# Delta scan of an audio tower: one-hot matmuls and indirect DMA as two ways of moving token rows to expert slots

## The chip, the cores and the metric

One Trainium2 chip, of which the kernel uses one core. The metric is the device time of one execution in microseconds. Engines: TensorE (PE, with weight loads as PEld), VectorE (DVE), ScalarE (ACT), GpSimd (POOL) and SyncE (SP). Instructions of an engine run in the order in which they were written; engines meet only at semaphores. DMAs are put on their way by SP, or, where each row has an index of its own, by GpSimd (DMA_INDIRECT).

## What is computed

The kernel is a four-layer tower over 16 sequences of 250 tokens with 128 features. The edit concerns the feed-forward part of the second layer, a gated delta rule with four experts, of which each token takes two:

```python
def _forward(h, Wq, Wgate, Wk, Wv, Wb, Wa, A_log, dt_bias, Wg, o_norm_weight, Wo):
    ...
    rw, sel = jax.lax.top_k(scores, TOPK)           # E = 4, TOPK = 2, H = 8, DK = DV = 64
    ...
    beta_e = beta[None] * m[..., None]              # m: which expert holds which token
    g_e = jnp.where(m[..., None], g[None], 0.0)
    def step(S, x):
        qt, kt, vt, bt, gt = x
        S = S * jnp.exp(gt)[..., None, None]
        kv = jnp.einsum('bhk,ebhkv->ebhv', kt, S)
        delta = (vt[None] - kv) * bt[..., None]
        S = S + kt[None, :, :, :, None] * delta[..., None, :]
        ot = jnp.einsum('bhk,ebhkv->ebhv', qt * scale, S)
        return (S, ot)
    _, o = jax.lax.scan(step, S0, xs)
    core = jnp.einsum('ble,eblhv->blhv', w_full, o)
    ...
    return core.reshape(Bs, Ls, VDIM) @ Wo
```

A token that an expert doesn't hold leaves its state alone. So the 2 x 250 kept (token, expert) pairs of a sequence can be sorted by expert and run as one row of slots, with a reset of the state where an expert begins.

## The kernel before

Every sequence has 512 slots, 8 tiles (`NCH`) of 64 (`CH`). Two sequences go together as a pair `m`, one on partitions 0 to 63 and one on 64 to 127, so the scan is 8 pairs (`PAIRS`) of 8 tiles `c`, 64 tiles `n = 8m + c`. `stage_delta_routing` (L2554) works out slots and weights for all tokens, `stage_delta_scan` (L2679) does the scan, `stage_delta_out` (L3520) the gate, the norm and the last projection from what the scan stored in DRAM (`kept`).

The scan's order is written out by hand, for each engine a function `tile(m, c)`. In tile `n`, TensorE reads the state (`from_state`), solves (`solve`), updates the state (`to_state`) and makes the output (`result`), and between these it prepares tile n+1: transposes (`turn`), inner products (`dots`), and the inverse of a 64 x 64 triangular matrix for each of 16 heads, by six doubling steps (`level` 1 to 6). It projects q, k and v for tile n+3 (`fill`) and makes decay sums for n+2 (`sums`, `decays`). VectorE and ScalarE move each level's results from PSUM to SBUF. GpSimd has masks and elementwise products: `fade`, `squares`, `first_factor`, `select`, `spread`.

Token rows get to slots by matmuls with one-hot matrices, and back again:

- GpSimd's `one_hot` (L3225 to L3230) builds for four blocks of 125 tokens a 125 x 512 matrix `ohw` with the routing weight at the token's slots, in tiles 2, 3 and 4 for the next pair. VectorE's `one_hot` (L3335) makes the 0/1 matrix `oh` at the end of tile 4.
- TensorE's `gather` (L2793) multiplies the normalised rows `xn` by `oh`, and `rates` (L2805) the betas and decays, after tile 4. ScalarE's `copy_x` stores `xT`; VectorE's `rates` stores `bgs`, and `rate` copies a tile of it to `bg` (L3351).
- TensorE's `turn_weights` (L2817) transposes `ohw`, half of it after tile 7 and half after tile 1; ScalarE's `copy_weights` stores it.
- TensorE's `tokens` (L2827) multiplies the outputs `o` by it, 16 matmuls of 512 columns at a time, after tiles 5, 6, 0 and 1. ScalarE (`first_half`) and VectorE (`second_half`) add the halves in `part_o`, VectorE squares and reduces them to `energy` (L3442, L3443), and SP stores them.
- `sums` makes decay sums and their exponentials `es` for every tile by three small matmuls and one Exp on ScalarE.

## Time and profile before

| | us |
|---|---|
| median of 3 runs | 5041.52 (5026.76 to 5058.08) |
| profiled execution, time | 5042.01 |
| its span, first to last instruction | 5040.3 |
| PE, DVE, ACT, POOL busy over the span | 3834.1, 2369.7, 1774.4, 1112.4 |
| mean granted TensorE clock | 0.861 |

Busy time and rows below come from the profiled execution; times of rows are us from the start of the span. A busy engine is not necessarily the one that others wait for.

### The profile page before, as it was taken

The numbers are of one execution on the slowest core, as the hardware profiler recorded it, in microseconds if no ns is written. First come the engines' busy times: TensorE is split into PE (matmuls) and PEld (weight loads), VectorE is DVE, ScalarE is ACT, GpSimd is POOL, SyncE is SP. The second block draws the span as 40 slices with busy tenths as digits, with TensorE's granted clock in tenths as the row PEclk, the third lists the DMA queues.
The fourth block names the chain that finished last, engine by engine and source line by source line (L and its number), as shares of the span: only waits on it lengthen the run. The fifth ranks groups of instructions, "written<-read, shape, count | busy, mean of one in ns | idle before, by whom it ended". The sixth has DMA issues, their size and how long they took to land. (4 is left out here: it accounts for less than half of the span.)

```text
span 5040.3 us, 147499 instructions
## 1 busy us (share of the span) xinstructions
PE 3834.1 (76%) x61716; PEld 2853.7 (57%) x61716; DVE 2369.7 (47%) x5852; ACT 1774.4 (35%) x3250; POOL 1112.4 (22%) x1093
## 2 busy tenths in 40 slices
PE   6403479838889888889898997788579997879626
PEld 5302445527666766666666674566457774545425
DVE  5550334345555555555555564455611115755622
ACT  1101125414444444444444442333233332324312
POOL 0015210024434334343434230000000001111034
PEclk6556669959999999999999998899879996978859
DMA  1212200000000000000000002112010000000034
GB/s 53 53 47 51 49 1 1 1 7 4 4 12 4 12 4 12 4 12 4 12 4 12 8 8 78 61 73 81 22 34 0 0 0 5 1 5 1 7 83 147
DMA packets 98898, 122.77 MB, mean 24 GB/s; under 512 B 13425, under 2 KB 77691, under 8 KB 98299
## 3 DMA queue, kind: packets, MB, share of 16 engines
q1 hardware_dynamic: 84347, 88.00, 6.3%
q0 software_dynamic: 13952, 25.97, 1.7%
q8 instruction: 475, 7.78, 0.6%
q14 instruction: 124, 1.02, 0.1%
HBM read 82.36 MB, written 31.47 MB: 23 GB/s over the span
## 5 line engine op out<-in xcount | busy, mean ns | idle before, releaser
L2936 PE MATMUL d_pB<-d_lev 64*64 64x64 f32 x4096 | 295.4, 221 | 8.9 <-issue 8.8
L2939 PE MATMUL d_pB<-d_lev,ident 64*64 64x64 f32 x4096 | 292.6, 219 | 2.7 <-issue 2.7
L3394 DVE TENSOR_TENSOR d_lev<-d_pA,d_lev 128x384 f32<-128x384 f32 x384 | 210.7, 555 | 155.7 <-PE d_pA L2924 154.8
L2203 POOL MEMSET a_zeros<- 128x512 f32 x2 | 1.1, 525 | 1233.9 <-POOLq L178 1233.9
L632 ACT ACTIVATE f2e_hid<-f2e_pH,f2e_b 128x500 f32<-128x500 f32 x256 | 173.5, 678 | 269.4 <-PE f2e_pH L605 268.3
L3155 ACT ACTIVATE d_lev<-d_pB 128x384 f32<-128x384 f32 x384 | 182.2, 487 | 234.6 <-PE d_pB L2939 234.1
L2924 PE MATMUL d_pA<-d_lev 64*64 64x128 f32 x3072 | 250.3, 273 | 18.6 <-issue 18.6
L2916 PEld LDWEIGHTS d_pA<-d_lev 64*64 64x64 f32 x4096 | 170.5, 133 | 153.2 <-issue 150.7
L595 PEld LDWEIGHTS f2e_pY<-f2e_w,f2e_hid 128*125 128x125 f32 x2048 | 231.7, 188 | 23.1 <-issue 22.1
L2916 PE MATMUL d_pA<-d_lev 64*64 64x64 f32 x4096 | 236.2, 231 | 9.5 <-issue 6.7
L605 PE MATMUL f2e_pH<-f_xT,f2e_w 128*128 x512 | 227.0, 586 | 19.1 <-DMA f2e_w<-in_L_ffn_w 19.1
L2933 PE MATMUL d_pB<-d_lev 64*64 64x64 f32 x3072 | 236.1, 227 | 4.1 <-issue 3.8
L595 PE MATMUL f2e_pY<-f2e_w,f2e_hid 128*125 128x128 f32 x2048 | 233.6, 273 | 0.0
L2919 PE MATMUL d_pB<-d_lev 64*64 64x64 f32 x4096 | 223.7, 226 | 2.7 <-issue 2.6
L651 DVE SCALAR_TENSOR_TENSOR f2e_acc<-f2e_pY,f2e_cg,f2e_acc 125x128 f32<-125x128 f32 x256 | 72.1, 344 | 316.8 <-PE f2e_pY L595 316.8
L2936 PEld LDWEIGHTS d_pB<-d_lev 64*64 64x64 f32 x4096 | 211.2, 136 | 10.5 <-issue 10.5
L3247 POOL TENSOR_TENSOR d_lev<-d_eye,d_bmT 128x256 f32<-128x256 f32 x128 | 90.8, 731 | 569.8 <-DVE d_bmT L3372 569.8
L2939 PEld LDWEIGHTS d_pB<-d_lev,ident 64*64 64x64 f32 x4096 | 212.8, 136 | 5.3 <-issue 4.3
L1836 PE MATMUL a_pT<-a_qa,a_kT 17*125 17x250 f32 x1024 | 160.3, 431 | 64.6 <-DVE a_mxs L2047 48.0
L2924 PEld LDWEIGHTS d_pA<-d_lev 64*64 64x64 f32 x3072 | 170.5, 135 | 23.7 <-issue 23.7
L1843 PE MATMUL a_pS<-a_kT,a_qT 16*125 16x250 f32 x1024 | 166.7, 447 | 0.0
L2919 PEld LDWEIGHTS d_pB<-d_lev 64*64 64x64 f32 x4096 | 164.3, 134 | 3.9 <-issue 3.9
(661 smaller groups left out, 10640.5 us busy)
## 6 DMA issues: line engine op xcount, KB each, us to landing
a_kT<-in_L_attn_k SPq DMA_DIRECT2D x16, 900.0 KB, 4.6
a_vT<-in_L_attn_v SPq DMA_DIRECT2D x16, 900.0 KB, 6.3
k_kept<-d_part_o SPq DMA_DIRECT2D x32, 250.0 KB
o_kept<-k_kept SPq DMA_DIRECT2D x16, 448.0 KB
tok_xT<-in_xT SPq DMA_DIRECT2D x16, 375.0 KB
f_rows<-f_outbox SPq DMA_DIRECT2D x12, 448.0 KB
f_outbox<-f0g_blank SPq DMA_DIRECT2D x2, 1980.0 KB
f_inbox<-f3g_blank SPq DMA_DIRECT2D x1, 2925.0 KB, 19.2
```

The source lines that it names most:

```text
L595: mm = nc.tensor.matmul(pY[e % 2][0:P, t * D:(t + 1) * D], hid[e % 2][:, c, t * P:(t + 1) * P], w2s[:, e, c, :], start=c == 0, stop=c == H ...
L605: nc.tensor.matmul(pH[c][:, 0:N], w1s[:, e, c * 128:(c + 1) * 128], ff.xT[:, bass.ds(g * N, N)], start=True, stop=True).then_inc(h_there, 1)
L632: nc.scalar.activation(hid[e % 2][:, c, :], pH[c][:, 0:N], gelu, bias=b1s[:, e, c:c + 1]).then_inc(gelu_done, 1)
L1843: ms = nc.tensor.matmul(self.two_banks(self.pS)[:, a, t, :], self.qT[(b + 1) % 3][r, g, t * P:(t + 1) * P], self.kT[(b + 1) % 3][r, g, :], ...
L2916: nc.tensor.matmul(near[half(r), 0, j, :], stay[half(r), T, j, :], stay[half(r), A, j, :], start=True, stop=True)
L2919: nc.tensor.matmul(far[half(1 - r), 0, j, :], swap[half(r), T, j, :], swap[half(r), A, j, :], start=True, stop=True)
L2924: mm = nc.tensor.matmul(near[half(r), 1:3, j, :], stay[half(r), A, j, :], stay[half(r), T:X_ + 1:X_ - T, j, :], start=True, stop=True)
L2933: nc.tensor.matmul(far[half(1 - r), 1, j, :], swap[half(r), A, j, :], swap[half(r), T, j, :], start=True, stop=True)
L2936: nc.tensor.matmul(far[half(1 - r), 2, j, :], swap[half(r), A, j, :], swap[half(r), X_, j, :], start=True, stop=False)
L2939: mm = nc.tensor.matmul(far[half(1 - r), 2, j, :], core.ident[half(r), half(r)], swap[half(r), X_, j, :], start=False, stop=True)
L3155: nc.scalar.activation(swap[:, A:X_ + 1:T - A], far, ACT.Copy).then_inc(S["swap_ready"], 1)
L3394: nc.vector.tensor_tensor(stay[:, A:X_ + 1:T - A], near, before[:, X_ - 2:X_ + 1], ALU.add).then_inc(S["stay_ready"], 1)
```

## The change

- Between layers: a DRAM tensor `inbox` with a row for each slot (8192) and one for each (token, choice), and a tensor `planes` with two rows of 512 for each token and one for each slot (class `Mail`). An inbox row holds the normalised row, the beta and decay, the destination row in `planes`, and the weight: 146 numbers.
- `stage_capacity_slots`, an earlier stage: GpSimd fills a 128 x 64 x 146 tile with zeros and default destinations, SP stores it to `inbox` and waits.
- `stage_l1_project`, an earlier stage: SP issues, behind its four loads, two DMAs that clear the 8000 token rows of `planes` from a zero tile.
- `stage_delta_routing`: 24 more steps on VectorE work out the slot's row (`r.to`) and the `meta` numbers.
- In the scan VectorE normalises into `rows` (two copies, the second by ScalarE's `second_rows`), GpSimd scatters them by 8 indirect DMAs for each pair (`scatter_rows`, tile 3), SP loads half a pair of slots at a time (`load`), and TensorE transposes them (`turn_x`, after tiles 0 and 4). VectorE's `rates` now reads the loaded rows, for four tiles at a time.
- Each tile's output is weighted by VectorE's `result` and scattered by one indirect DMA (`scatter_result`) to `planes`. SP loads both planes (`fetch`), GpSimd adds them and squares (`join`, tiles 4 to 7 of the next pair), VectorE reduces (`energies`), SP stores (`store`).
- Decay sums and their Exp are made for four tiles at once, in tiles 1 and 5. VectorE's `visible` multiplies the decay by the weight.
- Gone are `one_hot` on both engines, `gather`, the matmuls of `rates`, `turn_weights`, `copy_weights`, `tokens`, `first_half`, `second_half`, `rate`. GpSimd's loop over pairs is written out, and VectorE's first pair.

```diff
@@ stage_capacity_slots
+            def _(sp):
+                sp.wait_ge(blank_made, 2)
+                sp.dma_start(mail.inbox[0:SLOT_ROWS].rearrange("(p j) d -> p j d", p=128), blank[:]).then_inc(blank_sent, 16)
+                sp.wait_ge(blank_sent, 16)
...
+                nc.gpsimd.memset(blank[:], 0.0).then_inc(blank_made, 1)
@@ stage_l1_project
+                sp.dma_start(mail.planes[0:whole * 128].rearrange("(j p) n -> p j n", p=128),
+                             core.zero[:].unsqueeze(1).to_broadcast([128, whole, HW_])).then_inc(mail.planes_cleared, 16)
@@ stage_delta_routing
+                for c in range(1, NCH):
+                    step(nc.vector.tensor_scalar(key[:, :, 0:2], slot2[:], float(c * CH), float(CH), ALU.is_ge, ALU.mult))
+                    step(nc.vector.tensor_tensor(at[:], at[:], key[:, :, 0:2], ALU.add))
...
+                for k in range(2):
+                    step(nc.vector.tensor_copy(r.meta[:, :, k, 0:2 * H], bg[:]))
@@ stage_delta_scan, SP
+                def load(m, u):
+                    q = 2 * m + u
+                    sp.wait_ge(S["put"], 16 * 4 * TB * (m + 1))
+                    if m:
+                        sp.wait_ge(S["xT_there"], q - 1)
+                        sp.wait_ge(S["rates_ready"], q - 1)
+                    sp.dma_start(got[u][:], mail.inbox[q * HALF * 128:(q + 1) * HALF * 128].rearrange("(j p) d -> p j d", p=128)
+                                 ).then_inc(S[f"got_in{u}"], 16)
...
+                for m in range(2):
+                    for u in range(2):
+                        load(m, u)
                 for m in range(PAIRS):
-                    for t in range(TB):
-                        store(m, t)
+                    fetch(m)
+                    if m + 2 < PAIRS:
+                        load(m + 2, 0)
+                        load(m + 2, 1)
+                    store(m)
@@ TensorE
+                def turn_x(m, u):
+                    pe.wait_ge(S[f"got_in{u}"], 16 * m + 16)
+                    for i in range(HALF):
+                        mm = nc.tensor.transpose(pA[0][:, i * 128:(i + 1) * 128], got[u][:, i, 0:D], core.ident[:])
+                    mm.then_inc(S["xT_there"], 1)
...
-                    if c < 2 and not (isinstance(m, int) and m == 0):
-                        tokens(m - 1, 1, c, pA)
-                    if c == 1:
-                        pe.wait_ge(S["qkv_ready"], fills_by(n + 4))
-                        turn_weights(m, 1)
+                    if c == 0:
+                        turn_x(m, 1)
                     if c == 4 and following:
-                        gather(m + 1)
-                        rates(m + 1, n)
-                    if c in (5, 6):
-                        tokens(m, 0, c - 5, pA)
-                    if c == 7 and following:
-                        turn_weights(m + 1, 0)
+                        turn_x(m + 1, 0)
@@ ScalarE, tile
-                    if exists(n + 2):
-                        sums(n + 2, (c + 2) % 4)
+                    if c == 1:
+                        sums(m, 1)
+                    if c == 5 and following:
+                        sums(m + 1, 0)
@@ GpSimd
+                def scatter_rows(m, i):
+                    pool.wait_ge(S["rows_ready"], 5 * m + 5)
+                    pool.wait_ge(S["copied"], m + 1)
+                    for k in range(2):
+                        nc.gpsimd.indirect_dma_start(
+                            mail.inbox, bass.IndirectOffsetOnAxis(r.to[:, 2 * TB * m + i, k:k + 1], 0), rows[:, i, k, :], None
+                        ).then_inc(S["put"], 16)
+
+                def scatter_result(n):
+                    pool.wait_ge(S["o_ready"], n + 1)
+                    ...
+                    nc.gpsimd.indirect_dma_start(mail.planes, bass.IndirectOffsetOnAxis(dest[:, n % NCH, 0:1], 0),
+                                                 o[:, n % 4, :], None).then_inc(S[f"sent{n % 4}"], 16)
+
+                def join(m, i):
+                    pool.wait_ge(S["plane_in"], 16 * 2 * len(WIDTHS) * (m + 1))
+                    whole = plane[:, i, 0, :]
+                    nc.gpsimd.tensor_tensor(whole, whole, plane[:, i, 1, :], ALU.add).then_inc(S["summed"], 1)
+                    ...
+                    nc.gpsimd.tensor_tensor(square[:, i], heads, heads, ALU.mult).then_inc(S["squared"], 1)
...
                 def tile(m, c):
                     n = m * NCH + c
-                    fade(n, c % 4)
+                    fade(n)
+                    if n:
+                        scatter_result(n - 1)
...
+                    if m + 1 < PAIRS and c == 3:
+                        for i in range(2 * TB):
+                            scatter_rows(m + 1, i)
+                    if m and c >= HALF:
+                        join(m - 1, c - HALF)
@@ VectorE, result
-                    nc.vector.tensor_tensor(o[:, c, :].rearrange("p (n e) -> p n e", n=H), qs[:], eight(pC[1]), ALU.add
-                                            ).then_inc(S["o_ready"], 1)
+                    if not (isinstance(n, int) and n < 4):
+                        dve.wait_ge(S[f"sent{c % 4}"], 16 * (2 * m + c // 4))
+                    nc.vector.scalar_tensor_tensor(o[:, c % 4, :].rearrange("p (n e) -> p n e", n=H), eight(pC[1]), weight[:, c, :],
+                                                   qs[:], ALU.mult, ALU.add).then_inc(S["o_ready"], 1)
@@ VectorE, end of tile
-                        if lv == 4 and exists(n + 3):
-                            rate(n + 3, (c + 3) % NCH, m + (1 if c >= 5 else 0))
-                    following = exists((m + 1) * NCH)
-                    if c < 2 and not (isinstance(m, int) and m == 0):
-                        second_half(m - 1, c, pA, step)
-                    if c == 4 and following:
-                        one_hot(m + 1)
-                        rates(m + 1)
+                    if c == 0:
+                        rates(m, 1)
+                    if c == 1:
+                        visible(m, 1)
+                    if c == 4 and following:
+                        rates(m + 1, 0)
+                    if c == 5 and following:
+                        visible(m + 1, 0)
+                    if c == 1 and not (isinstance(m, int) and m < 2):
+                        energies(m - 2, 3)
+                    if c > 4 and not (isinstance(m, int) and m < 1):
+                        energies(m - 1, c - 5)
```

## Rows read from the trace of the kernel before

**Rows 1.** Windows, pair 3 and a load: us, busy, PEclk, DMA share, GB/s.
```profile
1894.00:2140.00 246.00, 215.84 (x5888) 167.68 (x5886) 132.95 (x291) 113.52 (x210) 95.66 (x85) 0.97 0.03 8
...
3083.00:3100.00 17.00, 8.09 (x19) 3.99 (x20) 6.99 (x11) 3.41 (x7) 0.00 (x0) 0.60 0.99 246
```

**Rows 2.** Timeline, VectorE: outputs of pair 3 (start us, us, line, out<-in).
```profile
1894.53 0.69 DVE L3430 TENSOR_TENSOR d_o<-d_qs,d_pC 128x512 f32<-128x512 f32 x1 [2.94 <-PE d_pC L2975]
...
1927.55 0.69 DVE L3430 TENSOR_TENSOR d_o<-d_qs,d_pC 128x512 f32<-128x512 f32 x1 [3.18 <-PE d_pC L2975]
...
1966.08 0.69 DVE L3430 TENSOR_TENSOR d_o<-d_qs,d_pC 128x512 f32<-128x512 f32 x1 [2.95 <-PE d_pC L2975]
...
1992.01 0.69 DVE L3430 TENSOR_TENSOR d_o<-d_qs,d_pC 128x512 f32<-128x512 f32 x1 [1.93 <-PE d_pC L2975]
...
2017.39 0.69 DVE L3430 TENSOR_TENSOR d_o<-d_qs,d_pC 128x512 f32<-128x512 f32 x1 [2.95 <-PE d_pC L2975]
...
2057.36 0.69 DVE L3430 TENSOR_TENSOR d_o<-d_qs,d_pC 128x512 f32<-128x512 f32 x1 [4.87 <-PE d_pC L2975]
...
2140.52 0.69 DVE L3430 TENSOR_TENSOR d_o<-d_qs,d_pC 128x512 f32<-128x512 f32 x1 [2.95 <-PE d_pC L2975]
```

**Rows 3.** Timeline, VectorE: outputs of tiles 0, 1, 8, 56 and 63.
```profile
1176.49 0.69 DVE L3430 TENSOR_TENSOR d_o<-d_qs,d_pC 128x512 f32<-128x512 f32 x1 [2.95 <-PE d_pC L2975]
...
1200.77 0.69 DVE L3430 TENSOR_TENSOR d_o<-d_qs,d_pC 128x512 f32<-128x512 f32 x1 [3.33 <-PE d_pC L2975]
...
1404.60 0.69 DVE L3430 TENSOR_TENSOR d_o<-d_qs,d_pC 128x512 f32<-128x512 f32 x1 [2.94 <-PE d_pC L2975]
...
2871.97 0.69 DVE L3430 TENSOR_TENSOR d_o<-d_qs,d_pC 128x512 f32<-128x512 f32 x1 [2.94 <-PE d_pC L2975]
...
3060.48 0.69 DVE L3430 TENSOR_TENSOR d_o<-d_qs,d_pC 128x512 f32<-128x512 f32 x1 [0.85 <-PE d_pC L2975]
```

**Rows 4.** Timeline, VectorE, where tile 0 gives way to tile 1.
```profile
1190.18 0.95 DVE L3388 TENSOR_TENSOR d_tt<-d_pB,d_lev 128x128 f32<-128x128 f32 x4 [1.64 <-PE d_pB L2909]
1191.22 0.76 DVE L3405 TENSOR_TENSOR d_wv<-d_pM,d_es 128x256 f32<-128x256 f32 x2
```

**Rows 5.** Timeline, VectorE: a small routing operation, a reduction of the scan.
```profile
1063.39 0.20 DVE L2643 TENSOR_SCALAR r_slot<-r_slot 125x64 f32<-125x64 f32 x1
...
3068.98 0.69 DVE L3443 TENSOR_REDUCE k_energy<-d_square 125x8 f32<-125x512 f32 x1
```

**Rows 6.** Timeline, GpSimd: tile 0, and an indirect DMA of another stage.
```profile
1195.87 1.42 POOL L3247 TENSOR_TENSOR d_lev<-d_eye,d_bmT 128x256 f32<-128x256 f32 x2 [5.58 <-DVE d_bmT L3372]
...
4843.20 1.19 POOL L1209 DMA_INDIRECT f_inbox<-f_rows,f_to  x1 [0.30 <-issue]
```

**Rows 7.** Indirect DMAs of L969 (64 of them), from issue to landing.
```profile
DMA to landing us min/median/max: 3.1/3.3/7.9
```

**Rows 8.** Timeline, ScalarE, ahead of the Exp of the decay sums.
```profile
1193.26 1.28 ACT L3121 ACT_TABLE_LOAD   x1
```

**Rows 9.** Timeline, start of the scan: GpSimd.
```profile
1084.68 6.10 POOL L3279 MEMSET d_lev<- 128x3584 f32 x2
```

**Rows 10.** Timeline, start of the scan: VectorE.
```profile
1084.76 6.53 DVE L3484 COPY d_up<-d_upto 64x64 f32<-64x64 f32 x1 [1.86 <-POOL d_after L3276]
```

**Rows 11.** Timeline, start of the scan: TensorE, first projections.
```profile
1125.97 1.98 PE L2833 MATMUL d_pM<-d_wqkv,d_xT 128*128 128x512 f32 x4
```

**Rows 12.** Timeline, SyncE: last load of one stage, first of the next.
```profile
596.60 0.43 SPq L1330 DMA_DIRECT2D p_deltaT<-in_l_deltaT  x1
...
652.55 3.59 SPq L1723 DMA_DIRECT2D a_g<-in_L_attn_g  x8
```

**Rows 13.** Timeline, VectorE: the first operation after the scan.
```profile
3080.85 0.29 DVE L3637 TENSOR_SCALAR k_energy<-k_energy 125x256 f32<-125x256 f32 x1 [5.53 <-PEq L79]
```

**Rows 14.** Timelines, GpSimd and VectorE, stage of the capacity slots.
```profile
228.34 0.30 POOL L820 TENSOR_SCALAR_AFFINE_SELECT f0c_before<-f0c_before 125x125 f32<-125x125 f32 x1
...
237.60 0.29 DVE L856 TENSOR_SCALAR f0c_m<-f0c_m 125x256 f32<-125x256 f32 x1
```

More of the change, by code:

```diff
@@ L2785, in _ @@
+                sp.wait_ge(S["stored"], 16 * len(WIDTHS) * PAIRS)
             @block.tensor
             def _(pe):
[L2787 to L2794 removed]
@@ L3490, in _ @@
                 feed(0)
-                one_hot(0)
                 dve.wait_ge(S["masks"], 9)
-                rates(0)
-                for n in range(3):
-                    rate(n, n, 0)
+                rates(0, 0)
+                visible(0, 0)
                 step = Chain(dve, S["chain"])
```

447 lines of the change are left out of this document (200 added, 247 removed).

## Prediction

> **What bounds the kernel now.** I read the windows first, pair by pair. In pair 3 TensorE is busy 215.8 of 246 us at a granted clock of 0.97, VectorE 133, ScalarE 114 and GpSimd 96 [rows 1]: the scan hangs on TensorE and on what makes it wait. Then I took the tile as the unit and read when VectorE writes the output of each. From one to the next in pair 3 it takes 33.0, 38.5, 25.9, 25.4, 40.0 us, and 83.2 us for the last three, 27.7 each; in all 246.0 [rows 2]. The first tile of the scan, behind which nothing of the old transport stands, takes 24.3 us, and the one from tile 3 to 4 of pair 3 takes 25.4 [rows 2, 3]. I take 24.8 us as a tile without transport. So 47.6 of the 246 us are transport: 8.2 after tile 0, 13.7 after 1, 1.1 after 2, 0.6 after 3, 15.2 after 4, 8.8 after 5 to 7 together. From the first output of pair 1 to that of pair 7 it is 1467.4 us, 244.6 a pair [rows 3]. Pair 0 takes 228.1, and pair 7, seven intervals, 188.5 [rows 3].
>
> Within a tile the place that counts is its end. VectorE's last products of level 6 end at 1191.13 and its first operation on the state's results starts at 1191.22 [rows 4]. TensorE's solve waits for that. What VectorE is given there lies on the path in full; what TensorE is given there (`gather` waits for the one-hots that VectorE makes in the same place) does too.
>
> **The change, part by part.** Durations are of one profiled execution, 5042.0 us (span 5040.3), 0.5 above the median of the runs; the sum is made against 5042.0.
>
> *Tiles of pairs 1 to 6.* Gone from the ends of tiles are `tokens`, `turn_weights`, `gather`, the old `rates`, VectorE's one-hots and the halves. Eight tiles of 24.8 are 198.4 us. What is new:
> - VectorE at tile ends. `rates` is six small operations at 0.20 [rows 5], 1.2 us, after tiles 0 and 4: 2.4. TensorE's `turn_x`, four transposes, lies beside it. `visible` is one small operation, twice: 0.4. `energies` is 0.69 [rows 5], say 0.7, four times: 2.8. The feed (four normalisations and a copy, in tile 2) was there before, but isn't in my 24.8; by the same two rows five operations are 1.0 to 3.4 us, and part of it fits ahead of the solve: 0.9. Together 6.5. From below it is 0, if the products of level 6 end earlier than TensorE can use them; from above 10.
> - GpSimd. Its first factor in tile 0 comes 19.4 us after the output at 1176.49, after 5.6 us of idling, so that its work had ended at 13.8 [rows 3, 6]. An indirect DMA takes it 1.18 us and 0.30 to the next, 1.49 [rows 6]. In seven of eight tiles there is one more of these and, in four, two elementwise operations of 512 columns (1.42 for two of 256 [rows 6], so about 1.3 each): 4.1 us within 5.6 us of idling, on the path nothing. Behind tile 3 stand eight of them, 11.9 us, ahead of the next tile's `fade`, `scatter_result`, `squares` and `first_factor`. 13.8 + 11.9 + 1.5, less about 2 for the wait for `bg` that is gone, makes the first factor due at 25.2 and done at 26.6, where TensorE's level 2 wants it at about 24.3. So 2.4 us a pair. Bounds: 0, and 14 if none of it hides.
> - ScalarE. The Exp table was loaded ahead of every tile's decay sums, in 1.28 us, in a gap [rows 8]; in six of eight tiles the load now falls to the Exp of the decay matrix, between levels 2 and 3. TensorE has a projection of some 1.1 us behind each level to cover it, so I put 0.3 of it on the path: 1.8 a pair. Bounds 0 and 7.7. The matmuls of `sums` go from six tiles, but they stand where TensorE waits for `ud` anyway: 0.
> - Waits. `load` for the next pair needs the rows in DRAM: the last of the eight issues ends near 25 us after output 3, it lands 3.3 us later [rows 7], and 0.3 MB take 1.2 us at 246 GB/s [rows 1] and some 2 us of latency, 32 us in all. `turn_x` stands at the end of tile 4, 36 to 39 us after output 3. It fits, by a few us. The ring of four outputs gives each scatter some 75 us to land: 0.
>
> A pair: 198.4 + 6.5 + 2.4 + 1.8 = 209.1, against 244.6: 35.5 less, times six, **213**.
>
> *Pair 0*: 198.4 + 3.7 (no energies) + 2.4 + 1.8 = 206.3 against 228.1, **22** less. *Pair 7*: five tiles of 24.8, two of about 21.3 (no projections left), 1.2 + 0.2 + 2.1 for VectorE and 1.0 for the table: 171.8 against 188.5, **17** less.
>
> *Start.* GpSimd clears `d_lev` in 6.1 us [rows 9] and VectorE's copy stands still for 6.5 meanwhile [rows 10]; the first projection is at 1125.97, 42.6 us after the stage begins [rows 11]. Now the scatter comes ahead of the clearing, and the chain is: masks, feed and second rows 5.4 us, eight issues 11.9, landing 3.3, load 3.5, transposes and copy 2: 26.1 us, 16.5 less; and of four table loads ahead of the first decay matrix one of 1.28 [rows 8] goes. **18** less. Bounds 8 and 22.
>
> *Behind the last output* the next stage begins 19.7 us after the end of the output [rows 3, 13]. Now: scatter and landing 4.5, both planes (1.0 MB) at 246 GB/s [rows 1] and latency 6.5, eight GpSimd operations 10, store 4, the closing of the stage 4: 29. **9** more. Bounds 3 and 16.
>
> *Earlier stages.* Routing: 22 steps of 0.20 + 0.03 [rows 5] and two copies of 0.7: **7** more. Planes: 16.4 MB at 246 GB/s [rows 1] are 67 us from 597 on, and the next stage's small loads stand behind them in the same queue at 652.6 [rows 12]; they land at about 664 rather than 658. Stores of 2 KB rows may be quicker than that load: **3** more, bounds 0 and 15 (SP may also be held while it issues). Blank slots: the clearing of 9344 columns, at 6.1 us for 7168 [rows 9], is 8.0 us of GpSimd, from 228.6 to 236.6, behind its last operation of that stage [rows 14]. At the scan's start it was a *copy* that stood still for as long as the clearing lasted [rows 10]. VectorE's first copy or operation with a scalar here starts at 237.6 [rows 14], behind it: 0, bounds 0 and 8. The Trainium skill (SBUF — State Buffer, "Who interferes with whom") says that operations of two SBUF inputs contend only with GpSimd work that reads SBUF, which a clearing doesn't; if its rule of two inputs held for a clearing too, the term would be 8.
>
> **Sum:** 5042 - 213 - 22 - 17 - 18 + 9 + 7 + 3 = **4791 us**.
>
> **Rivals.**
> - *The scatter holds the turn of the pair.* For it: GpSimd runs in order, and eight issues stand ahead of `fade`, on which the state depends; and the rows fit before `turn_x` by a few us only. Against it: the issue rows are steady at 1.49. If an issue takes 3.0 us there, or the rows land as much later, 12 us come on top in each of seven pairs: 4791 + 84 = 4875.
> - *The tile is shorter than I think.* At 24.3 instead of 24.8 over 63 tiles, 32 us less, and half of VectorE's additions hidden, 20 less: 4739. For it: TensorE's own work fills only 215.8 us of a pair that still has the old matmuls [rows 1].
> - *VectorE keeps GpSimd from writing descriptors.* Both engines touch SBUF, and one was held for 6.5 us by the other [rows 9, 10]. In the scan most VectorE operations are 0.7 us or less [rows 3, 4]; at one such hold for each issue the eight cost 5.6 a pair, over seven pairs 39: 4830. The Trainium skill (SBUF — State Buffer, "SBUF: two separate sides") warns of just this for indirect DMAs beside copies in VectorE's fast mode; only the feed's operations here are of that kind. No row of before shows the two together.
> - *Slower than before.* `scatter_result` stands ahead of `squares` and `first_factor` in GpSimd's queue in every tile. It has 5.6 us there [rows 6]. If a scatter of 128 rows of 2 KB costs GpSimd more, each us beyond falls on 63 tiles; 251/63 = 4.0 beyond, a cost of about 9.6 us, is where the gain is gone, and at 11 us the time is 5130. The rows near to it are 1.18 us for 125 rows of a quarter of that length [rows 6]; if the cost went by bytes, it would be 4.7 and still fit.
> - *The transport moves and doesn't shrink*: the trip over DRAM comes late by 35 us at each pair's turn. By the sum above it needs 32 us and has 36: 5040.
>
> **How the numbers follow.** The forecast, with its own range of 4755 to 4825, 0.56; the shorter tile 0.12; VectorE's hold 0.08; the held turn 0.16; slower 0.04; no gain 0.04. The range of **4735 to 4880** takes in all but the last two and the edges. A measurement of this kernel tells 1% (50 us) from no change: faster by more 0.92, within 0.04, slower 0.04.
>
> **What the next profile would show.** Outputs of VectorE 24 to 26 us apart, the longest step from tile 3 to 4 or 4 to 5 and under 30 us; no waiting of `turn_x` for a DMA; GpSimd's indirect DMAs of 1 to 1.2 us; energies of 0.7 us at tile ends, with TensorE's solve later by as much; the first projection some 26 us into the stage; 26 to 32 us between the last output and the next stage. I am wrong if GpSimd's DMA rows are over 3 us, if `d_lev` by GpSimd becomes what TensorE waits for in every tile, or if SyncE's issue of the planes keeps the projection stage from ending.

## The result, and the profile after

| | median, us | lowest to highest | runs |
|---|---|---|---|
| before | 5047.25 | 5026.76 to 5058.08 | 4 |
| after | 4891.27 | 4880.25 to 4919.58 | 4 |

The ratio is 0.9707, 95% interval 0.9665 to 0.9749: 2.9% faster. The profiled execution of the changed kernel took 4894.06 us (span 4892.3) against 5042 (span 5040.3) before. The forecast was 4791, its range 4735 to 4880. The sign was right; of 251 us 148 came, by the two profiled executions.

The stages, by SyncE's first issue in each (start us, us, line, out<-in), and VectorE's first operation behind the scan. The first block is of the changed kernel, the second of the one before (whose earlier rows are in [rows 12]); the third is the changed kernel behind the scan, as [rows 13] is for before:

```profile
596.59 0.36 SPq L1343 DMA_DIRECT2D a_W<-in_l_qkvS  x1
...
598.89 35.48 SPq L1347 DMA_DIRECT2D k_planes<-zero  x1
654.49 3.58 SPq L1741 DMA_DIRECT2D a_g<-in_L_attn_g  x8
...
1046.19 0.35 SPq L429 DMA_DIRECT2D r4g_w<-in_r_w  x1
1080.33 0.26 SPq L2605 DMA_DIRECT2D r4w_alog<-in_L_ffn_A_log  x1
...
1121.91 0.35 SPq L2819 DMA_DIRECT2D d_wqkv<-in_L_ffn_Wq  x1
```

```profile
1014.10 0.35 SPq L427 DMA_DIRECT2D r4g_w<-in_r_w  x1
1048.18 0.26 SPq L2572 DMA_DIRECT2D r4w_alog<-in_L_ffn_A_log  x1
...
1083.36 0.35 SPq L2772 DMA_DIRECT2D d_wqkv<-in_L_ffn_Wq  x1
```

```profile
2929.17 0.29 DVE L3642 TENSOR_SCALAR k_energy<-k_energy 125x256 f32<-125x256 f32 x1 [5.26 <-PEq L80]
```

VectorE's outputs, which [rows 2] and [rows 3] show before: tiles 0 and 8; then tiles 24 and 26, in pair 3, and tile 32; tiles 56 and 63.

```profile
1200.56 0.75 DVE L3442 SCALAR_TENSOR_TENSOR d_o<-d_pC,d_weight,d_qs 128x512 f32<-128x512 f32 x1 [2.90 <-PE d_pC L3012]
...
1408.45 0.75 DVE L3442 SCALAR_TENSOR_TENSOR d_o<-d_pC,d_weight,d_qs 128x512 f32<-128x512 f32 x1 [4.37 <-PE d_pC L3012]
...
1847.77 0.75 DVE L3442 SCALAR_TENSOR_TENSOR d_o<-d_pC,d_weight,d_qs 128x512 f32<-128x512 f32 x1 [7.01 <-PE d_pC L3012]
...
1908.27 0.75 DVE L3442 SCALAR_TENSOR_TENSOR d_o<-d_pC,d_weight,d_qs 128x512 f32<-128x512 f32 x1 [4.61 <-PE d_pC L3012]
...
2066.32 0.75 DVE L3442 SCALAR_TENSOR_TENSOR d_o<-d_pC,d_weight,d_qs 128x512 f32<-128x512 f32 x1 [6.07 <-PE d_pC L3012]
...
2725.22 0.75 DVE L3442 SCALAR_TENSOR_TENSOR d_o<-d_pC,d_weight,d_qs 128x512 f32<-128x512 f32 x1 [7.28 <-PE d_pC L3012]
...
2899.15 0.75 DVE L3442 SCALAR_TENSOR_TENSOR d_o<-d_pC,d_weight,d_qs 128x512 f32<-128x512 f32 x1
```

From these rows each term of the sum can be measured (differences of starts; minus is time won):

| term | forecast | measured | how |
|---|---|---|---|
| projection stage ahead of the attention, with the clearing of the planes | +3 | +0.6 | 596.59 to 654.49 is 57.9; before 57.3 |
| first-layer attention (not touched) | 0 | **+30** | 654.49 to 1046.19 is 391.7; before 361.5 |
| routing | +7 | +6.4 | 1080.33 to 1121.91 is 41.6; before 35.2 |
| start of the scan to the first output | -18 | -14.5 | 78.65; before 93.1 |
| pair 0 | -22 | -20 | 207.9; before 228.1 |
| pairs 1 to 6 | -213 | **-150.6** | 1316.8, 219.5 a pair; before 244.6 |
| pair 7 | -17 | -14.6 | 173.9; before 188.5 |
| last output to the next stage | +9 | +9.7 | 30.0; before 20.4 |
| all later stages | 0 | +3.7 | 1963.1; before 1959.4 |

With 1.3 us ahead of 596.59 that is 148 us of the 148. Two terms hold 93 of the 103 us that are missing: pairs 1 to 6 (62) and a stage that nobody touched (30).

**Pairs 1 to 6.** The mean intervals into tiles 0 to 7 are 30.7, 26.9, 33.1, 23.6, 26.5, 27.5, 25.4 and 25.4 us. Those into tiles 3, 6 and 7 are as I expected. Those into tiles 0 and 2 are 5 and 7 us too long. The windows of pair 3 and of all six pairs (us, busy of TensorE, its weight loads, VectorE, ScalarE, GpSimd, clock, DMA share, GB/s) answer to [rows 1]:

```profile
1847.70:2066.40 218.70, 185.80 (x5671) 150.22 (x5669) 132.24 (x280) 107.69 (x197) 106.24 (x96) 0.98 0.12 33
1408.40:2725.20 1316.80, 1122.87 (x33933) 911.25 (x33923) 794.58 (x1673) 646.27 (x1182) 637.91 (x577) 0.97 0.12 33
```

TensorE lost 30 us of work in pair 3, as meant, but it idles as much as before: 32.9 us of 218.7, where it was 30.2 of 246. The waits in pairs 1 to 6, after and then before (line, what it waited for: us in total, times, longest), name the idling:

```profile
PE d_pM L2987 <- issue: 40.0, 12, 5.2
PE d_pM L2996 <- DVE d_wv L3417: 31.3, 36, 2.1
PE d_pM L3005 <- issue: 20.4, 32, 0.7
PE d_pA L2931 <- issue: 18.1, 6, 4.4
...
PE d_pA L2953 <- ACT d_lev L3157: 9.0, 24, 0.5
PE d_pA L2953 <- POOL d_lev L3255: 2.8, 6, 0.7
```

```profile
PE d_pM L2959 <- DVE d_wv L3407: 42.0, 41, 4.1
PE d_pM L2950 <- issue: 38.7, 18, 3.3
PE d_pA L2793 <- DVE d_oh L3335: 25.8, 6, 5.5
```

"issue" is time in which the engine waits for no semaphore. All such rows summed give 140.2 us after and 85.8 before: 54 us more. That this is near to the 62 that are missing proves nothing, since the largest row hardly moved (38.7 before at L2950, 40.0 now at L2987), and 20.4 of it are at L3005, where before 10.5 us were put down to VectorE's `d_ud` (L2968). So the sum shows where to look, and not the price. Two places stand out. One is L2987, the first products of tile 2, twice a pair: 12 stalls, 40.0 us. The other is L2931, level 1 for the next tile, in tile 0: once a pair, 18.1 us. Here is one of each on TensorE's timeline, and the windows around the next stall of the first kind, a pair later (columns as above):

```profile
1844.81 0.37 PE L2931 MATMUL d_pA<-d_bmT,d_bm 64*64 64x64 f32 x1 [2.52 <-issue]
...
1892.85 0.92 PE L2987 MATMUL d_pM<-d_state,d_kqT 64*64 64x64 f32 x24 [5.16 <-issue]
```

```profile
2106.00:2111.40 5.40, 0.61 (x22) 0.50 (x20) 1.63 (x6) 0.04 (x1) 0.00 (x0) 0.92 0.05 8
2111.40:2125.00 13.60, 11.18 (x320) 10.14 (x324) 6.73 (x19) 3.50 (x8) 2.46 (x3) 0.78 0.02 5
```

For 5.4 us the engines all but stand still (VectorE works for 1.63 of them), and in the 13.6 us behind it the granted clock is 0.78. Tile 2 is where the body of TensorE's loop begins (it runs over tiles 2 to 7 and the next pair's 0 and 1), so the jump back lies just ahead of the row of L2987. The Trainium skill (Runtime: NRT & Kernel Launch, "Instruction fetch mechanics") says that a taken branch to code outside the pages that the engine holds makes it wait until the target has been fetched. The rows fit that, with 5.2 us here and, by the group's 40.0 us, 6.7 a pair. Before, the same jump made TensorE stand still for nearly as long; here in pair 3:

```profile
1951.84 0.35 PE L2950 MATMUL d_pM<-d_state,d_kqT 64*64 64x64 f32 x9 [3.30 <-issue]
1954.40 0.81 PE L2950 MATMUL d_pM<-d_state,d_kqT 64*64 64x64 f32 x20 [2.21 <-issue]
```

The stall at L2931 comes while the planes of the pair before are being loaded; the next such load, with the DMA queues 0.77 busy, is in this window, at whose end L2931 stalls again for 2.8 us:

```profile
2054.00:2065.00 11.00, 6.62 (x200) 5.96 (x200) 5.51 (x14) 3.00 (x7) 1.42 (x2) 1.00 0.77 188
```

In these 11 us one packet of instructions (16 KB) arrived on the largest instruction queue; over pairs 1 to 6 the mean is 2.4 in 11 us.

**The attention.** The work is the same in both kernels. The clock isn't. After, from 702 to 837:

```profile
702.00:756.00 54.00, 51.57 (x380) 29.27 (x376) 15.11 (x29) 18.64 (x24) 2.66 (x8) 0.63 0.01 2
756.00:837.00 81.00, 77.36 (x568) 44.29 (x564) 23.88 (x42) 29.04 (x36) 4.00 (x12) 0.63 0.00 1
```

Before, in the first of these stretches:

```profile
702.00:756.00 54.00, 50.79 (x474) 30.15 (x475) 19.42 (x34) 22.57 (x29) 4.02 (x12) 0.80 0.01 2
```

TensorE is as busy in both, but at 0.63 (mostly its 1.2 GHz level) it gets through 380 matmuls where it gets through 474 at 0.80. It leaves that level at about 837 us (0.98 from there to 850) rather than 727 (0.94 from there to 756).

**The steps that held.** At the turn of pair 4 GpSimd's rows are these (eight scatters of rows from 2157.83 on, the last one shown, then the result's scatter and the first factor; `fade` and `squares` stand between them):

```profile
2157.83 1.48 POOL L3221 DMA_INDIRECT k_inbox<-d_rows,r_to  x1 [0.19 <-issue]
...
2168.57 1.19 POOL L3221 DMA_INDIRECT k_inbox<-d_rows,r_to  x1 [0.30 <-issue]
...
2171.01 1.03 POOL L3229 DMA_INDIRECT k_planes<-d_o,d_dest  x1 [0.17 <-issue]
...
2173.90 1.42 POOL L3255 TENSOR_TENSOR d_lev<-d_eye,d_bmT 128x256 f32<-128x256 f32 x2
```

The first factor ends 27 us after output 3 at 2148.28; the forecast had 26.6. A scatter of 128 rows of 2 KB costs GpSimd 1.03 us, less than the 1.19 for 125 rows of a quarter of that. The first projection of the scan answers to [rows 11]:

```profile
1146.17 3.78 PE L2869 MATMUL d_pM<-d_wqkv,d_xT 128*128 128x512 f32 x4 [0.69 <-ACT d_xT L3111]
```

The first projection is 24.3 us into the stage (forecast 26.1, before 42.6). From there to the first output it takes 54.4 us, where it took 50.5 before: the granted clock is 0.66 from 1160 to 1180, and before it was 0.83 and more from 1126 on.

### The profile page after: what moved, and what is told of

The parts are those of the page before. It is cut to its first block and busy times, and to the rows that moved or that the text cites. A ratio compares the mean times of both kernels' runs of the same rounds, so it can differ in the third digit from the quotient of the medians.

```text
span 4892.3 us, 142944 instructions
## 1 busy us (share of the span) xinstructions
PE 3636.1 (74%) x59892; PEld 2736.3 (56%) x59892; DVE 2364.3 (48%) x5781; ACT 1725.9 (35%) x3144; POOL 1208.3 (25%) x1192
## 5 line engine op out<-in xcount | busy, mean ns | idle before, releaser
L2976 PE MATMUL d_pB<-d_lev,ident 64*64 64x64 f32 x4096 | 290.5, 219 | 10.1 <-issue 10.1
L2953 PE MATMUL d_pA<-d_lev 64*64 64x64 f32 x4096 | 242.2, 231 | 32.9 <-ACT d_lev L3157 14.7
L2976 PEld LDWEIGHTS d_pB<-d_lev,ident 64*64 64x64 f32 x4096 | 212.1, 135 | 11.0 <-issue 10.9
L3375 DVE TENSOR_TENSOR d_qk<-d_qk,d_norm 128x512 f32<-128x512 f32 x128 | 187.3, 1502 | 2.2
## 6 DMA issues: line engine op xcount, KB each, us to landing
k_planes<-zero SPq DMA_DIRECT2D x1, 15872.0 KB, 43.8
```

What stands on the lines that cost most here:

```text
L2953: nc.tensor.matmul(near[half(r), 0, j, :], stay[half(r), T, j, :], stay[half(r), A, j, :], start=True, stop=True)
L2976: mm = nc.tensor.matmul(far[half(1 - r), 2, j, :], core.ident[half(r), half(r)], swap[half(r), X_, j, :], start=False, stop=True)
L3375: last = nc.vector.tensor_tensor(heads, heads, per_row(norm[:, i]), ALU.mult)
```

## The experiments

There are two theories for the scan: **J**, TensorE's jump back costs some 6.5 us, which nothing covers any more; **D**, its instructions are late where 2 MB of planes are being loaded. The rivals put the stalls down to the work of the tile in which they stand. For the attention: **T**, the clearing of the planes keeps the clock down; **C**, it is chance. The intervals that are named are means over pairs 1 to 6 of one profile. How well such a mean repeats can be read from two kernels that have the same scan: 219.5 and 223.3 us a pair (the changed kernel and the fourth experiment). So I read places, and sums only where they move by more than 4 us. Between the same two kernels a single place differs by up to 2.2 us (27.5 and 29.7 into tile 5), so a place counts where a stall that can be named comes or goes with it.

Each ratio is to runs of the kernel before that were timed beside the run.

| run | median, us | ratio to before, 95% | us a pair | into tiles 0+1 | into 2 | into 3 | into 4 | TensorE "issue" in pairs 1 to 6 |
|---|---|---|---|---|---|---|---|---|
| changed kernel | 4891.3 | 0.971 (0.967 to 0.975) | 219.5 | 57.6 | 33.1 | 23.6 | 26.5 | 140.2 |
| boundary at tile 4 | 4911.0 | 0.971 (0.964 to 0.979) | 225.8 | 57.3 | 27.9 | 27.4 | 34.3 | 165 |
| planes loaded later | 4886.7 | 0.967 (0.960 to 0.974) | 221.9 | 54.5 | 33.7 | 29.6 | 24.9 | 145.2 |
| no loop on TensorE | 4848.1 | 0.956 (0.950 to 0.962) | 212.0 | 54.9 | 27.7 | 24.8 | 27.0 | 92 |
| clearing moved | 4900.3 | 0.968 (0.961 to 0.974) | 223.3 | 58.6 | 32.8 | 23.9 | 26.3 | |
| before, no loop on TensorE | 5034.4 | 0.993 (0.989 to 0.996) | 242.9 | 60.6 | 37.6 | 24.7 | 26.0 | 48.3 (before: 85.8) |
| no loop, loads apart | 4803.6 | 0.949 (0.944 to 0.953) | 211.6 | 51.4 | 28.5 | 24.6 | 27.6 | 87.5 |
| no loop on three engines | 4849.6 | 0.959 (0.953 to 0.965) | 214.7 | 57.3 | 24.8 | 25.0 | 27.8 | |
| no loop, energies twice | 4841.2 | 0.956 (0.952 to 0.960) | 214.8 | 55.0 | 28.3 | 24.3 | 27.1 | |
| loop, loads apart | 4880.1 | 0.964 (0.961 to 0.968) | 219.2 | 54.9 | 34.4 | 24.2 | 26.4 | 135.2 |
| no loops, loads apart | 4822.2 | 0.954 (0.952 to 0.957) | 209.4 | 51.6 | 25.2 | 25.3 | 27.4 | 80 |
| no loop, loads apart, scatters halved | 4799.1 | 0.951 (0.948 to 0.954) | 210.8 | 52.1 | 28.7 | 24.7 | 27.2 | |
| all, and denser attention | 4799.1 | 0.951 (0.947 to 0.954) | 209.3 | 53.0 | 25.9 | 24.5 | 26.8 | 86.3 |

**1. TensorE's loop boundary at tile 4.**

```
                 for c in range(4):          # was 2
                     tile(0, c)
                 with pe.Fori(0, PAIRS - 1) as m:
                     for c in range(4, NCH): # was 2
                         tile(m, c)
                     for c in range(4):      # was 2
                         tile(m + 1, c)
```

> TensorE's loop body starts at tile 4 of a pair and ends behind tile 3 of the next (before: tile 2 and tile 1); VectorE's and ScalarE's loops stay. Theory J (the 4.8 + 1.6 us in which TensorE waits for nothing at its jump back are the price of the jump, some 6.5 us each): in pairs 1 to 6 the interval into tile 2 falls from 31 to 33 us to 26 to 27, and that into tile 4 grows from 26 to 27 us to 32 to 33; the pair stays at 219 to 220 us and the whole at 4880 to 4900. Rival F (the stall belongs to tile 2, by VectorE's feed, ScalarE's jump or the first matmul reading pM): the interval into tile 2 stays at 31 to 33 and that into tile 4 at 26 to 27. The stall of 2.8 to 4.4 us on the way into tile 0 stays in place by both.

The stall went with the jump: into tile 4 34.3 us, 7.8 more, into tile 2 5.2 less. The waits, with 7.2 us as the longest at the jump:

```profile
PE d_pM L2987 <- issue: 52.8, 12, 7.2
...
PE d_pC L3012 <- issue: 26.6, 9, 5.3
```

Theory J holds in place and rather more in price: the pair took 225.8 us and not 219 to 220, the whole 4911 and not 4880 to 4900. Tile 3 grew by 3.8 us too. In each pair TensorE has two more stalls without a wait there, at L2869 and L2931, 1.4 and 1.6 us on average; why they come isn't known.

**2. The planes' load two tiles later.**

```
+                    if m + 1 < PAIRS:
+                        sp.wait_ge(S["sent2"], 16 * (2 * m + 3))
                     fetch(m)
```

> SyncE issues the load of a pair's planes (2.0 MB in 11 us, 238 GB/s) two tiles later, behind the result of tile 2 of the next pair. Theory D (TensorE's 2.8 to 4.4 us without a wait on the way into tile 0 or 1 come because its instructions arrive by DMA behind that load): the interval that holds them falls to 25 to 26 us and the one two to three tiles later grows by 3 to 5. Rival P (a fixed place in the code, whatever the queues carry): nothing moves, 219 to 220 us a pair. Both leave the interval into tile 2 at 31 to 33 us and the whole at 4880 to 4900.

Into tile 0 3.2 us less (27.5), into tile 3 6.0 us more (29.6). L2931 has gone from the long stalls, and a product that comes behind it takes its place, once a pair:

```profile
PE d_pM L2989 <- issue: 40.9, 13, 5.1
...
PE d_pC L2908 <- issue: 21.7, 7, 4.7
```

The stall follows the load, so theory D holds in place. Its sizes don't fit as well: 25 to 26 us were expected into tile 0, 3 to 5 more into the later tile, and 219 to 220 a pair, which took 221.9.

**3. TensorE's tiles written out.** `for m in range(PAIRS): for c in range(NCH): tile(m, c)` in place of the loop and what stands around it.

> TensorE's 64 tiles are written out one behind the other, without a loop. Theory J (the jump costs 6.5 us): the interval into tile 2 falls to 26 to 27 us in pairs 1 to 6, so 36 to 42 us less in the scan and 4845 to 4860 in all. Rival F (tile 2's own work): 4880 to 4900. A third outcome, that code without a jump is fetched more slowly, would show as stalls without a wait spread over all tiles, and 4900 or more.

Into tile 2 27.7 us (forecast of theory J 26 to 27), 7.5 us a pair less, 48 us less of "issue", and 39 to 63 us less than the three kernels timed beside it. The waits that are left, then the instruction queue (q8, the largest) in pairs 1 to 6 of this kernel and of the changed one (count of packets, MB):

```profile
PE d_pM L2996 <- DVE d_wv L3411: 47.4, 46, 3.4
...
PE d_pB L2976 <- issue: 11.5, 8, 5.6
```

```profile
q8 instruction: 270, 4.42, 1.4%
```

```profile
q8 instruction: 288, 4.72, 1.5%
```

The loop saves no fetching: with it 4.72 MB of instructions come in, without it 4.42. The stall of 5.6 us at L2976 is new in that line, but it isn't the third outcome that I named. It stands in tile 1 of pair 3, behind a load of planes that is issued at 1825.7 us, and four pairs have one of 3.5 to 5.6 us in that tile: it is the load's stall, a tile later than in the changed kernel.

**4. The clearing moved.** The two issues of L1345 and L1347 go from the projection stage into the routing stage, behind its two loads.

> The clearing of the planes (15.9 MB, SyncE held for 35.5 us) moves from the projection ahead of the first-layer attention to the routing stage just ahead of the scan. Theory T (its traffic, or the 2 us by which it shifts the attention's start, keeps TensorE's granted clock at its half level there, 0.61 in 702 to 822): the attention takes 361 to 365 us again in place of 391.7, and the whole 4860 to 4870. Rival C (the clock rises later by chance of the run, whatever the clear does): the attention differs from run to run among all four of these kernels, between 361 and 392 us, with or without the clear in front of it. The routing stage may end up to 9 us later, or the scan start, since 44 us of landing then lie in its 41.6 us.

The attention took 379.5 us, not 361 to 365, without the clearing in front. Over all profiles it took, with the clearing in front, 391.7, 355.6, 355.5, 396.3, 391.7, 355.5, 389.6, 391.4, 358.4 and 355.5 us (in the order of the table), and without it 361.5, 363.0 and 379.5. In the third experiment and in the first the same stretch of the same code reads:

```profile
702.00:756.00 54.00, 51.57 (x384) 29.13 (x376) 15.59 (x27) 19.26 (x24) 2.68 (x8) 0.63 0.01 1
```

```profile
702.00:756.00 54.00, 51.16 (x482) 29.97 (x478) 19.51 (x35) 23.60 (x31) 4.00 (x12) 0.82 0.01 2
```

The clearing is in front in both. So T falls as the only cause: with the clearing in front the stage takes 355.5 us as well as 396.3. C fits, but each kernel has one profile, so no two profiles show it within one kernel. A cause in each kernel's own code or layout isn't excluded. What speaks for C is that the timed runs of one kernel go with their mean clock: in experiment 11 from 4783.4 us at 0.865 to 4822.2 at 0.856. That the clearing shifts the odds isn't excluded: five of ten with it are over 389, none of three without it. The routing stage took 41.6 us with and without the clearing in it.

**5. The kernel before, without TensorE's loop.** This asks whether the jump was in the 244.6 us from which the forecast started. The edit is that of experiment 3.

> The kernel before with TensorE's 64 tiles written out, without its loop. In the changed kernel this took 7 to 8 us a pair off. Theory S (the price of the jump was in the 244.6 us of a pair before too, and the prediction booked it as transport that goes away): the interval into tile 2 falls from 38.5 us to 32 to 34 and the pair to 237 to 240 us; the whole is 30 to 45 us faster, 5000 to 5015. Rival H (before, the jump lay beside a wait for VectorE's halves and one-hots and cost nothing): 38 us into tile 2 still, 243 to 246 us a pair, 5030 to 5050 in all.

```profile
PE d_pM L2959 <- DVE d_wv L3401: 78.6, 47, 6.1
...
PE d_pM L2950 <- issue: 10.9, 12, 1.1
```

The stalls at the jump fell from 38.7 us to 10.9, and all "issue" by 37.5 us, 6.3 a pair. In their place the wait for VectorE's `d_wv` rose from 42.0 to 78.6. The profile shows 1.7 us a pair won, and the interval into tile 2 is 37.6 us, where it was 38.2. So in the profile rival H is right: before, the jump lay beside work of VectorE that TensorE then had to wait for anyway. The timed runs don't say the same. The ratio, 0.993, is 37 us, within theory S's 30 to 45, and the pairs show 10 of them. The median, 5034.4, lies in H's range only because this round's runs of before were slow (5061.7). Where the other 27 us are stays open, and with it whether the jump cost 1.7 us a pair before or up to 6.

**6. No loop on TensorE, loads apart.** On top of experiment 3, the planes come in four parts, each with a semaphore of its own:

```
-                    for k in range(2):
+                    for i in range(2 * TB):
+                        if i and m + 1 < PAIRS:
+                            sp.wait_ge(S[f"sent{i - 1}"], 16 * (2 * m + 3))
+                        for k in range(2):
...
-                            sp.dma_start(plane[some, :, k, :], ...
-                                         ).then_inc(S["plane_in"], 16)
+                                sp.dma_start(plane[some, i, k, :], ...
+                                             ).then_inc(S[f"plane_in{i}"], 16)
```

> The changed kernel without TensorE's loop, and with the load of a pair's planes (2.0 MB) cut into four of 0.5 MB, one a tile behind the results of the next pair's tiles. Theory D (TensorE's instructions queue behind the 11 us of load): into tiles 0 and 1, which without the loop took 26.1 and 28.8, together 2 to 4 us less, and no more than 1 us on any of the four tiles with a load; 208 to 210 us a pair and 4825 to 4840 in all. Rival (what the load costs it costs by its bytes, wherever they are): the same 3 us spread over four tiles, 211 to 213 us a pair.

Into tiles 0 and 1 51.4 us, 3.5 less, as D expects. But the pair took 211.6 us, not 208 to 210: in pair 1 the interval into tile 4 was 32.7 and in pair 2 the one into tile 2 31.3 us. It is the rival's 211 to 213. The four parts take the long stalls away (in tiles 0 and 1 no "issue" stall is over 1.4 us any more), but the pair as a whole is hardly shorter than the 212.0 of experiment 3. The whole is faster than expected, 4804 us. Of the 39 us between the ratios of this run and experiment 3, 6 are behind the last output: from there to the next stage it takes 23.8 us rather than 30.0. The attention's chance may be a part of the rest.

**7. No loop on three engines.** Experiment 3, and ScalarE's and VectorE's tiles written out too.

> The changed kernel with the loops of TensorE, ScalarE and VectorE all written out; GpSimd had none already. If VectorE's and ScalarE's jumps cost as TensorE's did, the interval into tile 2 (27.7 us with only TensorE's loop gone, 26.6 expected of a tile that holds the feed) falls by 1 to 2 us, 210 to 211 us a pair. If their jumps lie under TensorE's work: 212 us a pair as before. If four streams of code without a jump crowd the queues, stalls without a wait grow elsewhere: 213 or more.

Into tile 2 24.8 us, 2.9 less than with TensorE's loop alone gone: their jumps do cost there. Into tiles 0 and 1 it took 2.4 us more, and the sum was 214.7. Both things were among the outcomes, and they cancel. The whole wasn't faster than with TensorE's loop alone gone (0.959 against 0.956).

**8. Energies twice.** Experiment 3, and a second reduction of 0.69 us beside each of VectorE's four.

> The changed kernel without TensorE's loop, and with each of the four reductions of 0.69 us that VectorE makes at tile ends done twice, the first into a spare buffer. By the prediction (what VectorE is given at the end of a tile lies on the path in full): 2.8 us more a pair, in the intervals into tiles 2 and 6, 7, 0: 214.8 against 212.0, some 20 us in all. Rival (the products of level 6 or TensorE's own work leave a gap there): nothing, 212 us.

214.8 against 212.0 us a pair, just the 2.8 expected. That is within what two executions differ by, and the ratios of the two kernels are the same, 0.956. One row speaks for the forecast's view of the place: TensorE's wait for `d_wv` rose from 47.4 to 57.8 us, 1.7 a pair. For the full 2.8 the run is inconclusive.

**9. The loop kept, loads apart.** The edit of experiment 6 on the changed kernel.

> The changed kernel, TensorE's loop kept, with the load of a pair's planes cut into four of 0.5 MB, one a tile. Theory D (its instructions queue behind the one load of 2.0 MB): the interval into tile 0 falls from 30.7 to 25 to 27 us; the one into tile 2, where the jump is, stays at 32 to 34 or grows by up to 1.5, since a small load now lies close to it. 214 to 217 us a pair against 219.5, and 15 to 30 us less in all than the changed kernel's 0.969 to 0.971 of the time before: 0.963 to 0.967. Rival (the load costs by its bytes): 219 to 220 us a pair.

Into tile 0 28.0 us and not 25 to 27, into tile 2 34.4, the pair 219.2 and not 214 to 217. The places and the pair missed the expectation and are those of the rival. Beside the jump the parts win at tile 0 (2.7 us) what they lose at tiles 2, 3, 5 and 7. The ratio, 0.964, lies in the 0.963 to 0.967 that was expected; 6 us of it are again behind the last output.

**10. No loops, loads apart.** The edits of 7 and 6 together.

> No loop on TensorE, ScalarE and VectorE, and the planes loaded in four parts. With both stalls gone the forecast's own sum should hold: 25 us into tiles 0 and 2, 26 into tile 1, 27 to 28 into tiles 4 and 5 behind the eight scatters, 207 to 210 us a pair, and some 0.948 of the time before. Rival (three streams written out need more instruction traffic than two, and that costs what VectorE's and ScalarE's jumps gave): 212 to 215 us a pair, 0.953 or more.

209.4 us a pair; the forecast's sum is 209.1. Against experiment 7 that is 5.3 us a pair less by the loads alone, and the "issue" waits fall from 103.5 to 80 us. Waits and window of pairs 1 to 6:

```profile
PE d_pM L3000 <- DVE d_wv L3409: 34.1, 45, 2.1
PE d_pA L2957 <- ACT d_lev L3155: 27.3, 36, 0.9
```

```profile
1371.00:2628.00 1257.00, 1101.60 (x33944) 892.98 (x33939) 797.67 (x1674) 643.87 (x1182) 638.81 (x577) 0.99 0.11 34
```

The largest waits are for other engines again, and the clock is 0.99 where it was 0.97: TensorE is busy 1101.6 us for the same products that took 1122.9 in the changed kernel, so a third of what the pairs won is clock and not waiting. The profiled execution, in which the attention took 358.4 us, has a span of 4787.5 and was the fastest of the six runs. Their median is 4822.2, and the ratio of 0.954 misses the expected 0.948; it is what the rival said (0.953 or more). So the pair came as forecast and the whole didn't. Experiment 12, whose profiled execution is an ordinary one, has 209.3 us a pair again.

The 36 waits for ScalarE are six a pair, 0.76 us each. They lie in tiles 0, 1, 3, 4, 5 and 7, where ScalarE's Exp of the decay matrix (L3129) has a table load of 1.28 us ahead of it; in tiles 2 and 6 it has none, and TensorE doesn't wait there. This is the table load of the forecast: 4.6 us a pair here. In the changed kernel the same wait is 9.0 us, 1.5 a pair.

**11. The scatters of the turn halved.** On experiment 6, `scatter_rows` for i = 0, 1 behind tile 3 as before, for i = 2, 3 in tile 4 behind `first_factor`.

> Only TensorE's loop gone, planes in four parts, and of the eight scatters at the turn of a pair four are issued behind tile 3's work as before and four behind the first factor of the next tile, so that they no longer stand ahead of it. By the prediction the eight cost 2.4 us a pair, because the first factor comes late: the interval into tile 5 then falls by 1.5 to 2.5 us from 26.9 (26.5 to 28.5 in the other kernels), that into tile 4 stays, and turning the rows of the next pair still waits for no DMA. If the eight are hidden: no change. If the later half comes too late: TensorE waits for the load at the end of tile 4, up to 6 us a pair more.

Into tile 5 26.3 us against 26.9 (and 27.5 in the changed kernel); no wait for the load. The move of an interval by 0.6 us is less than such a place varies. But TensorE's wait for GpSimd's first factor says the same: 3.6 us in experiment 6, none here, so 0.6 us a pair. In the changed kernel it is 2.8 us, 0.5 a pair, where the forecast had 2.4. The ratio is 0.951.

**12. All of it, and a denser start of the attention.** Experiments 7, 6 and 11 together, and in the attention:

```
-            spin(core, self.pW, self.zeros, 1)
+            spin(core, self.pW, self.zeros, 2 if b < 4 else 1)
```

> All of the last three steps together (no loops on three engines, planes loaded in four parts, scatters of the turn halved), and in the first four of the sixteen sequences of the first-layer attention two of the idle-filling products of 128x512 where there was one, eight more in all, some 8 us of TensorE. In the scan: 208 to 209.5 us a pair. In the attention, theory W (a denser TensorE at its start lets the clock rise at once): 358 to 366 us, with a granted clock over 0.9 from 735 us on, and all timed runs within 15 us of each other, 4780 to 4795. Rival C (when the clock rises is chance of the run): 355 plus 8 us in some runs and 390 plus 8 in others, a spread of 35 to 40 us among the timed runs as in the two kernels before this.

The attention took 364.6 us, with a clock of 0.92 from 735 us on, as W says. But the six timed runs lie between 4785.5 and 4830.7, 45 us apart, as wide as without. W isn't shown. In the scan the pair took 209.3 us (208 to 209.5 expected). The median, 4799.07 us, 0.9507 (0.9474 to 0.954) of before, is that of experiment 11 within a tenth of a microsecond. Experiments 11 and 12 are both faster than the changed kernel and than before: their intervals end at 0.954, that of the changed kernel begins at 0.967.

## Why the prediction was right and wrong

**Bound and direction: right.** The scan hung on TensorE and on what it waits for at tile ends. The new transport won 25.1 us of 244.6 a pair.

**Tiles of pairs 1 to 6: the step that failed.** "I take 24.8 us as a tile without transport. So 47.6 of the 246 us are transport." Everything above 24.8 was booked as work that goes away, and only new work was added. Of the 62 us that this left out, two things were in no term:
- TensorE's jump back at tile 2, 7.5 us a pair, 45 in all (experiment 3), with 6.7 of standing still and a lower clock behind it. It was in the trace of before (L2950, 38.7 us of "issue" in these pairs) and is in no term. By the profile of experiment 5 it cost 1.7 a pair there, as VectorE's work lay beside it, and the change took this cover away; by the timed runs it may have cost up to 6, and was then booked as transport. Either way the step that failed is the same, and a careful reading could have avoided it: the prediction asks for each edit what hides it, and didn't ask what stood in the 47.6 us besides transport, or what the removed work itself hid.
- The load of the planes. SyncE's loads were priced at nothing once they were off the path. While one runs TensorE stands still for 2.5 to 6 us without a semaphore wait, and the stall moves with the load (experiments 2, 3, 6). That it is the instructions that come late is inferred from this. The price of it is less sure than the place: cutting the load up won 0.4 and 0.3 us a pair in experiments 6 and 9, within noise, and 5.3 in experiment 10.

With both away, and the jumps of ScalarE and VectorE too, the pair takes 209.4 and 209.3 us in two profiles (experiments 10 and 12), against 209.1 forecast. That the sum comes so near is in part luck, as its terms were off both ways. The eight scatters made TensorE wait 0.5 us rather than 2.4, the table loads 1.5 us in the changed kernel and 4.6 in experiment 10 rather than 1.8, and VectorE's energies are at most 2.8 as assumed. The interval into tile 3, to which nothing was added, was 23.6 to 25.3 us where no new stall lay in it (24.8 assumed). The sum of pair 7 has a slip: its terms give 171.1 and not 171.8, still 17 us less.

**Pairs 0 and 7, start, tail, routing, planes: right within 4 us each.** These are 57 us of gain and 19 of cost, measured 49 and 17. The start was 3.5 us short. Of the start's parts the chain won 18.3 us rather than 16.5, and what follows it lost 3.9 where 1.3 less was forecast. The clearing of the planes, with bounds of 0 to 15, was hidden. It was priced by the rate of a load, 67 us; it landed 43.8 us after its issue, ahead of the next stage's loads, and SyncE was held for 35.5 us by the issue.

**The attention: missing from the range.** The forecast put every stage that wasn't touched at nothing, in the sum and in the range. This one adds 30 us in this profile by the clock. The other kernels had anything from 355 to 396 us, and before's 361.5 was near the good end. By the profiles alone the gain without this would be 178 us; by the ratio's interval it is 127 to 169. So some of it may be in the medians as well, and whether the clearing shifts the odds is open.

**The rivals.** The held turn gave 4875, near to the result, but its mechanism didn't occur: issues came every 1.5 us, and in pairs 1 to 6 `turn_x` waited for nothing. VectorE didn't hold GpSimd's issues (1.0 to 1.5 us, all 128). The Trainium skill's warning on indirect DMAs beside VectorE's fast copies (SBUF — State Buffer, "SBUF: two separate sides") thus cost nothing that the rows show. `scatter_result` was 1.03 us, far from the 9.6 at which the gain would have gone. The trip over DRAM was in time. Shorter tiles didn't come. None of the rivals named the jump, the load or the clock. Among the signs of being wrong, the longest step was to be from tile 3 to 4 or 4 to 5 and under 30 us; it was the one into tile 2, at 33.1.

## What to carry to other kernels

When work is taken off the path, look for what lay beside it: an "issue" wait of the bounding engine at a loop's first line may be a cost that is waiting for its cover to go. If the tiles are a few tens of microseconds long, compare a loop with its tiles written out, and look at what the bounding engine does while a large load runs; cutting the load up paid only once all the jumps were gone. Before a stage that wasn't touched is explained, look at its clock in several executions of one kernel.

## What the runs showed of the hardware

- TensorE's jump back took 6.4 to 7.3 us of standing still in the changed kernel and 5.2 to 5.5 before, and behind one of the jumps the granted clock was 0.78 for 13.6 us. The instructions came in packets of 16 KB (4.72 MB in 288), and about as many with the loop as without (270).
- While a load of 2 MB ran, at 0.77 of the DMA queues, TensorE stalled for 2.5 to 6 us, in whichever tile the load was put.
- One and the same attention stage took 355 to 396 us, by how long TensorE stayed mostly at 1.2 GHz (0.63 granted) while it was 95% busy.
- An indirect DMA's cost on GpSimd didn't go by bytes here: 1.03 us for 128 rows of 2 KB, 1.19 for 125 rows of 0.6 KB. SyncE was held for 35.5 us by the issue of a clearing of 15,872 KB, which landed after 43.8 us.
- VectorE's normalisation of queries and keys (`unit`) got slower. Before and after, mean ns of one:

```profile
L3365 DVE TENSOR_TENSOR d_qk<-d_qk,d_norm 128x512 f32<-128x512 f32 x86 | 82.0, 991 | 1.5
```

```profile
L3375 DVE TENSOR_TENSOR d_qk<-d_qk,d_norm 128x512 f32<-128x512 f32 x96 | 141.3, 1510 | 1.7
```

It is 1 us a tile of VectorE's time. GpSimd's product `gm`, which now starts while `unit` runs and before waited for VectorE's `bg`, got longer too, from a mean of 1043 ns to 1490. So the two seem to hold each other up; no run separated them. Whether any of it lies on the path wasn't tried either.
